# Last chunk of the shared MLP packed into one fill, and moved ahead of the expert tiles in two of four FFN stages

**Trace summary.** One profiled execution on the slowest core, in us unless ns is written; L12 is line 12 of the kernel. 1 busy time (PEld: TensorE's weight loads), 2 busy tenths in 40 slices (PEclk: granted clock), 3 DMA queues, 4 the chain that ended last, 5 costly groups with the idle time before them and its releaser, 6 DMA issues. The chain is left out here.

```text
span 1732.4 us, 28014 instructions
## 1 busy us (share of the span) xinstructions
PE 1471.9 (85%) x10122; PEld 1108.3 (64%) x10128; DVE 917.3 (53%) x1982; ACT 753.5 (43%) x1872; POOL 409.9 (24%) x328
## 2 busy tenths in 40 slices
PE   6999999995798789999899879878886787898597
PEld 4777787874576667767676657665555566533465
DVE  5766665663731846555565564166565315376613
ACT  5565656561333333443434433433443332576242
POOL 2607061210235211110201004520000451100262
PEclk9999999997899999999999989988898898899799
DMA  3002020100612401010000051230003323000523
GB/s 146 28 13 80 2 92 2 55 2 25 224 51 77 143 3 41 1 42 0 12 30 1 1 205 49 80 105 1 1 1 118 115 75 98 1 1 1 184 83 116
DMA packets 42997, 99.90 MB, mean 58 GB/s; under 512 B 7168, under 2 KB 21760, under 8 KB 42752
## 3 DMA queue, kind: packets, MB, share of 16 engines
q1 hardware_dynamic: 32736, 69.85, 11.7%
q0 software_dynamic: 9984, 28.32, 5.0%
q10 hardware_dynamic: 160, 0.13, 0.0%
HBM read 79.93 MB, written 18.35 MB: 57 GB/s over the span
## 5 line engine op out<-in xcount | busy, mean ns | idle before, releaser
L800 DVE TENSOR_TENSOR s_h_e<-s_bank,s_silu_e 128x176 f32<-128x176 f32 x92 | 31.4, 341 | 224.0 <-ACT s_silu_e L595 205.1
L472 PE MATMUL s_bank<-s_expert_w,s_xe 128*128 x368 | 130.5, 479 | 0.8 <-ACT s_xe L589 0.7
L496 PE MATMUL s_bank<-s_expert_w,s_he 88*128 x368 | 98.5, 390 | 30.3 <-ACT s_he L601 30.3
L349 POOL DMA_INDIRECT expert_rows<-s_y,s_to_row x92 | 91.0, 989 | 128.4 <-ACT s_y L607 117.1
L124 POOL TENSOR_SCALAR ln_var<-ln_moments 128x4 f32<-128x4 f32 x16 | 4.1, 258 | 493.2 <-DVE ln_moments L117 369.1
L342 POOL DMA_INDIRECT s_xg<-normed_rows,s_from_row x92 | 90.9, 988 | 120.3 <-DVE s_from_row L720 93.5
L496 PEld LDWEIGHTS s_bank<-s_expert_w,s_he 88*128 88x128 f32 x368 | 68.8, 192 | 62.1 <-issue 43.3
L2526 POOL TENSOR_TENSOR s_w_hi<-s_w_raw,zero 128x1024 fp32r<-128x1024 f32 x25 | 54.8, 2192 | 220.3 <-PE s_memory L80 188.0
L1131 ACT ACTIVATE s_scratch<-s_bank,s_neg_max 128x128 f32<-128x128 f32 (+3 forms) x128 | 67.2, 528 | 89.4 <-DVE s_neg_max L1221 89.4
L1221 DVE TENSOR_REDUCE s_neg_max<-s_bank 128x1 f32<-128x128 f32 (+3 forms) x128 | 59.8, 488 | 74.1 <-PE s_bank L1034 74.0
L78 PE MATMUL s_bank<-xn_t_hi,s_w_hi 128*128 128x512 f32 x208 | 90.4, 435 | 8.9 <-DVE s_earlier L659 6.5
(11 more groups left out here) (383 smaller groups left out, 4283.7 us busy)
## 6 DMA issues: line engine op xcount, KB each, us to landing
s_expert_w<-in_experts SPq DMA_DIRECT2D x32, 608.0 KB, 12.7
s_w_raw<-in_wa_o SPq DMA_DIRECT2D x16, 512.0 KB, 4.3
s_yg<-expert_rows SPq DMA_DIRECT2D x32, 256.0 KB, 4.7
s_raw<-in_shared SPq DMA_DIRECT2D x16, 384.0 KB, 7.3
normed_rows<-s_ln_xn POOLq DMA_DIRECT2D x8, 512.0 KB, 9.2
s_w_raw<-in_wa_k SPq DMA_DIRECT2D x4, 512.0 KB, 3.9
s_w_raw<-in_wa_v SPq DMA_DIRECT2D x4, 512.0 KB, 3.4
s_w_raw<-in_wa_q SPq DMA_DIRECT2D x4, 512.0 KB, 4.8
```

The source lines that it names most:

```text
L349: pool.indirect_dma_start(out=y_rows[:, :], out_offset=bass.IndirectOffsetOnAxis(ap=to_row[:, i:i + 1].bitcast(U32), axis=0), in_=y[:, i % ...
L472: last = pe.matmul(u_bank[i % 2][:, 0:2 * INTER], xe[:, i % 2, x], expert_of(P, i, w), start=c == 0, stop=c == DC - 1, skip_group_check=True)
L496: last = pe.matmul(y_bank[i % 2][:, 0:D], he[0:IHALF, i % 2, h], expert_of(IHALF, i, w), start=c == 0, stop=c == 1, skip_group_check=True)
```

**Old kernel.**

| what | value |
|---|---|
| time, median of 3 runs | 1735.75 us (1730.38 to 1736.9) |
| the profiled execution's own time, its span | 1734.19 us, 1732.4 us |
| busy: PE, DVE, ACT, POOL | 1471.9, 917.3, 753.5, 409.9 us |
| granted TensorE clock over the span | 0.946 |
| granted clock in 1629 to 1633, 1633 to 1637, 1637 to 1641, 1641 to 1645, 1645 to 1649 us (stage 8, end of routing and first tiles) | 1.00, 0.99, 0.50, 0.50, 0.73 |
| granted clock in every 3 us of 546 to 582 us (stage 2, end) | 1.00 |

**Reference program.**

```python
# L0_ffn: shared 704 columns, with a sigmoid gate of its own
shared = _silu_and_mul(x @ shared_gate_up_w.T) @ shared_down_w.T
shared = shared * jax.nn.sigmoid(x @ shared_gate_w.T)
# L1_ffn: shared 176 columns (sw1 gate, sw2 up, sw3 down), no gate of its own
# both: routed part, summed over the experts chosen for a token
h = _silu_and_mul(x @ w13[e].T) @ w2[e].T
combined = combined + w_e[:, None] * h
out = shared + combined
```

**Patch.** Gate and up columns of the last chunk (at most 64 of each) are laid side by side in one block of 128 columns, so that one fill makes both: gate in partitions 0 to 63 of the bank, up in 64 to 127. ScalarE writes the silu of the lower half to partitions 64 to 127, VectorE works on those partitions alone, and `down` contracts over them. In all four FFN stages the last chunk's `up` has 6 matmuls per half of the tokens in place of 12. In stages 6 and 8, `n_first` becomes 2: the last chunk's `up`, `h_of` and `h_low` run between the routing and the tiles, the tail keeps clear_acc and the two `down`, and VectorE's owner list is made after the `h_of` of the last chunk. In stages 2 and 4 the order stays.

```diff
--- before.py
+++ after.py
@@ -215,7 +215,7 @@
 
     n_shared = shared.shape[0]
     early = n_shared > 2
-    n_first = n_shared - 2 if early else 1
+    n_first = n_shared - 2 if early else n_shared
     x_rows, y_rows = scratch
     with ExitStack() as ctx:
         sem = ctx.enter_context(Semaphores(nc, name))
@@ -298,6 +298,10 @@
 
             engine.wait_ge(acc_read, (4 if early else 0) + n + 1)
 
+        def rows_of(n):
+
+            return slice(P // 2, P) if n == n_shared - 1 else slice(0, P)
+
         def halves(n):
             return w_hi[:, n % 3, :], w_lo[:, n % 3, :]
 
@@ -373,7 +377,11 @@
                 pe.wait_ge(raw_lo_done, n + 1)
                 if n:
                     pe.wait_ge(silu_done, 2 * n + half - 1)
+                if n == n_shared - 1:
+                    pe.wait_ge(h_done, 2 * n + half - 1)
                 fill(gate_bank[half], SH_GATE, n, half).then_inc(gate_ready, 1)
+                if n == n_shared - 1:
+                    return
                 if n:
                     pe.wait_ge(h_done, 2 * n + half - 1)
                 fill(up_bank[half], SH_UP, n, half).then_inc(up_ready, 1)
@@ -382,9 +390,10 @@
                 pe.wait_ge(h_lo_done, 2 * n + 2)
                 for t in range(NT):
                     at = slice(t * P, (t + 1) * P)
+                    k = rows_of(n)
                     last = product(pe, acc[t // 2][:, t % 2 * D:(t % 2 + 1) * D],
-                                   (h_hi[:, n % 2, at], h_lo[:, n % 2, at]),
-                                   (w_hi[:, n % 3, SH_DOWN:SH_DOWN + D], w_lo[:, n % 3, SH_DOWN:SH_DOWN + D]),
+                                   (h_hi[k, n % 2, at], h_lo[k, n % 2, at]),
+                                   (w_hi[k, n % 3, SH_DOWN:SH_DOWN + D], w_lo[k, n % 3, SH_DOWN:SH_DOWN + D]),
                                    False, last_of_run)
                     if last_of_run and t % 2 == 1 and t < NT - 1:
                         last.then_inc(acc_ready, 1)
@@ -439,6 +448,9 @@
                 up(1, 0)
                 up(1, 1)
             list_rows()
+            if not early:
+                up(1, 0)
+                up(1, 1)
             pe.wait_ge(rows_known, 1)
             if early:
                 clear_acc()
@@ -527,8 +539,9 @@
 
             pe.wait_ge(xe_done, TILES)
             pe.wait_ge(h_e_done, TILES)
-            up(n_first, 0)
-            up(n_first, 1)
+            if early:
+                up(n_first, 0)
+                up(n_first, 1)
             pe.wait_ge(he_done, TILES)
             pe.wait_ge(y_done, TILES)
             clear_acc()
@@ -570,12 +583,13 @@
                         act.wait_ge(gate_ready, 2 * n + half + 1)
                         if n:
                             act.wait_ge(h_done, 2 * n + half - 1)
-                        act.activation(silu[:, half, :], gate_bank[half][:], ACT.Silu).then_inc(silu_done, 1)
+                        act.activation(silu[rows_of(n), half, :], gate_bank[half][0:P // 2, :] if n == n_shared - 1 else gate_bank[half][:],
+                                       ACT.Silu).then_inc(silu_done, 1)
                     if n >= 2:
                         act.wait_ge(w_used, n - 1)
                     for half in range(NHALF):
                         act.wait_ge(h_done, 2 * n + half + 1)
-                        act.activation(h_hi[:, n % 2, half * HALF:(half + 1) * HALF], h_full[:, half, :],
+                        act.activation(h_hi[rows_of(n), n % 2, half * HALF:(half + 1) * HALF], h_full[rows_of(n), half, :],
                                        ACT.Copy).then_inc(h_hi_done, 1)
                     if 1 <= n and n + 2 < n_shared:
                         high(n + 2)
@@ -634,17 +648,20 @@
 
             def h_of(n, half):
                 dve.wait_ge(silu_done, 2 * n + half + 1)
-                dve.wait_ge(up_ready, 2 * n + half + 1)
+                if n < n_shared - 1:
+                    dve.wait_ge(up_ready, 2 * n + half + 1)
                 if n:
                     dve.wait_ge(h_hi_done, 2 * n + half - 1)
                     dve.wait_ge(h_lo_done, 2 * n + half - 1)
-                dve.tensor_tensor(h_full[:, half, :], up_bank[half][:], silu[:, half, :], ALU.mult).then_inc(h_done, 1)
+                k, up_rows = rows_of(n), (gate_bank if n == n_shared - 1 else up_bank)[half]
+                dve.tensor_tensor(h_full[k, half, :], up_rows[k, :], silu[k, half, :], ALU.mult).then_inc(h_done, 1)
 
             def h_low(n, half):
                 at = slice(half * HALF, (half + 1) * HALF)
                 dve.wait_ge(h_hi_done, 2 * n + half + 1)
                 dve.wait_ge(h_done, 2 * n + half + 1)
-                dve.tensor_tensor(h_lo[:, n % 2, at], h_full[:, half, :], f32(h_hi[:, n % 2, at]),
+                k = rows_of(n)
+                dve.tensor_tensor(h_lo[k, n % 2, at], h_full[k, half, :], f32(h_hi[k, n % 2, at]),
                                   ALU.subtract).then_inc(h_lo_done, 1)
 
             norm.statistics(dve)
@@ -723,14 +740,17 @@
             else:
                 h_of(0, 0)
                 h_of(0, 1)
+                for half in range(NHALF):
+                    h_low(0, half)
+                    h_of(1, half)
             then(dve.tensor_reduce(upto[:], before[:, 1, :, :], AX.X, ALU.add))
             then(dve.tensor_tensor(passed[:], tile_of_expert, upto[:].unsqueeze(1).broadcast_to([P, TILES, N_EXP]),
                                    ALU.is_ge))
             then(dve.tensor_reduce(owner_f[:], passed[:], AX.X, ALU.add))
             dve.tensor_scalar(owner[:], owner_f[:], float(N_EXP - 1), None, ALU.min).then_inc(owner_done, 1)
             if not early:
-                h_low(0, 0)
-                h_low(0, 1)
+                h_low(1, 0)
+                h_low(1, 1)
 
             def shared_run(some):
                 for n in some:
@@ -780,7 +800,8 @@
                     if n == 1:
                         following.moments(dve, 0)
 
-            shared_run(range(1, n_first))
+            if early:
+                shared_run(range(1, n_first))
             if renormalise:
 
                 then(dve.tensor_tensor(row_sum[:], top8[:, :, 0], top8[:, :, 1], ALU.add))
@@ -805,10 +826,11 @@
                     add_shared(b, 1)
             for i in range(TILES):
                 h_of_tile(i)
-            for half in range(NHALF):
-                h_of(n_first, half)
-            for half in range(NHALF):
-                h_low(n_first, half)
+            if early:
+                for half in range(NHALF):
+                    h_of(n_first, half)
+                for half in range(NHALF):
+                    h_low(n_first, half)
             add_tiles(0)
             if early:
                 h_of(n_shared - 1, 0)
@@ -3106,11 +3128,14 @@
     whole = np.zeros((n, P, SH_COLS), np.float32)
     for k in range(n):
         at = slice(k * P, min((k + 1) * P, len(gate)))
-        m = at.stop - at.start
+        m, mixed = at.stop - at.start, k == n - 1
+        assert m <= (P // 2 if mixed else P)
         for c in range(DC):
+            to_up = SH_GATE + c * P + P // 2 if mixed else SH_UP + c * P
             whole[k, :, SH_GATE + c * P:SH_GATE + c * P + m] = gate[at, c * P:(c + 1) * P].T
-            whole[k, :, SH_UP + c * P:SH_UP + c * P + m] = up[at, c * P:(c + 1) * P].T
-        whole[k, :m, SH_DOWN:SH_DOWN + D] = down[at]
+            whole[k, :, to_up:to_up + m] = up[at, c * P:(c + 1) * P].T
+        to_down = P // 2 if mixed else 0
+        whole[k, to_down:to_down + m, SH_DOWN:SH_DOWN + D] = down[at]
     return whole
```

**Predicted.** The prediction took the serial chain before the first tile of stages 6 and 8 as the bound: 3.5 us lost per stage, 7 in all, less 1 us in stages 2 and 4, 6 us: 1741.5 us, range 1735 to 1747.

**Outcome.** Change in run time: +0.46%.

The kernel after takes 1743.21 us in the median of 17 runs; the kernel before, in as many runs beside it, 1735.75 us. The ratio is 1.0046, 95% interval 1.0025 to 1.0066: slower by 7.5 us between the medians, by about 8 us as the ratio has it (interval 4.3 to 11.5 us). The profiled execution took 1741.2 us.

A forecast was written before the change was run, and what follows sets the result against it.

The forecast's parts named there:

- The chain ahead of the tiles: Stages 6 and 8: first tile waits for first product, fills, silu, product and owner list; starts 5 us later per stage.
- What was to come back: Stages 6 and 8: part of the 5 us delay returns through landed gathers and perhaps clock, leaving 3.5 us lost per stage.
- The clock part: Stages 6 and 8: TensorE may come to the tiles at a higher clock; no separate size given.
- the strongest way to the other side: Stages 6 and 8: fills raise clock, first tiles regain nearly all delay, emptier tails give about 1 us per stage: 1732 us.
- The tails: Stages 6 and 8: matmuls taken out lie beside the path, VectorE's adds end later; counted as nothing.
- In stages 2 and 4 the prediction allowed 1 us in all: Packed fill saves 2.8 us of TensorE each, but VectorE waited only 0.52 us: at most about 1 us for both.

**Why the prediction was right.**

**The main cause, as forecast.** The kernel is slower because the last chunk's fill, silu, product and the owner list now stand one behind the other in front of the first tile of stages 6 and 8. From the first gather to the first transposition the traces show 8.85 and 8.26 us in place of 2.91 and 2.85 us, +11.35 us together. With the packing kept and the move alone undone, the gap was 2.88 and 2.94 us again, and the kernel took 1733.8 us, ratio 0.9996 (0.9979 to 1.0013) to the kernel before, against 1.0046 (1.0025 to 1.0066) with the move.

**The chain ahead of the tiles.** The prediction built it from rows: first product, two fills of six matmuls at 0.43 us, silu, product, owner list, first tile about 5 us late. Measured: 5.94 us late in stage 6, 5.41 us in stage 8. In stage 6 the fills held to 0.3 us (5.5 us against 5.2). What the prediction undercounted lies at the end: from the owner list's last operation to the first transposition 0.87 us pass, where it allowed 0.2 us. In the code TensorE waits for the list there and then loads the first tile's expert number from it; with the list made early, the first transposition began 0.15 us after the last product. In stage 8 the chain's length came out almost exactly (8.3 us from the first fill on, forecast and measured), and that was luck: the same 0.86 us stood at the end, but the clock rose within the second fill, so the two fills took 4.65 us in place of 5.2.

Three runs took out one link each. With the packed fill issued ahead of the list of rows, in two free banks, the gap fell to 6.1 us (the kernel took 1736.09 us). With VectorE's owner list put ahead of the last chunk's products it fell to 6.9 us (1737.69 us). With matmuls of zeros that kept TensorE busy, so that the fill ran at full clock, it fell to 6.6 us (1738.96 us). So 2.8 of the 5.9 us added in stage 6 are the fill, with its wait and its clock, and the rest is work of VectorE and ScalarE that no tile needed yet, and the 0.87 us behind the list. How the savings add up was not tried. The TensorE part can be set beside the Trainium skill (TensorE: Matmul & The Clock Gate, "Wait — 56ns, not 53.3ns?"): 426.7 ns from start to start for 512 columns at 1.2 GHz, about 216 ns at 2.4 GHz. The traces agree with the first figure (0.43 us in the kernel after); at full clock the added matmuls of zeros (bf16) were about 0.215 us apart, which agrees with the second, but the fill's own 32-bit matmuls 0.23 us apart.

**What was to come back.** Of the 5 us the prediction took 1.5 us back per stage: both gathers landed, perhaps a higher clock. Measured from the first gather to the first scatter, stage 6 went from 12.25 to 17.63 us and stage 8 from 12.84 to 17.61 us, +5.4 and +4.8 us: 0.6 us per stage came back, not 1.5. This was the mis-sized term. The clock part did not come: behind the fills of stage 6 the granted clock was at 1.00 for most of 4 us (0.92 and 0.94 in the mean of two windows), while TensorE waited 3.45 us for the owner list; the first two transpositions still had it, the first expert matmuls ran at 0.50. In stage 8 it was 0.50 from the first transposition on. With the owner list ahead of the products TensorE waited only 1.50 us, the first tiles ran at 1.00, and the first scatter came 14.4 and 14.2 us after the first gather. That is also why the strongest way to the other side (the fills raise the clock and the tiles win the delay back) did not happen.

**The tails.** The prediction gave the matmuls taken from the tails of stages 6 and 8 no value, since VectorE's adds of the read-back rows end later than they do. Right: last scatter to last shared add went from 18.22 to 18.12 us in stage 6, and in stage 8 to the end from 19.98 to 20.25 us. VectorE, freed of the last chunk, simply waited 11.10 us for the read-back. In stages 2 and 4 the prediction allowed 1 us in all; the tails gained 0.08 and 0.10 us, 0.18 in all, although the wait of 0.52 us for the last fill in stage 2 is gone. The adds there ended 9.50 in place of 9.70 us after they began, and the shared adds behind them gave half of it back.

**The total.** The prediction added 6 us to 1735.75 us (1741.75, which it gave as 1741.5); the medians say 7.5 us, the ratio about 8. That these lie so near to each other is in part luck. With the terms as the traces have them, 5.4 and 4.8 us lost up to the first scatter and 0.2 us gained in stages 2 and 4, the same sum would have come to 10 us; the interval of the measured difference, 4.3 to 11.5 us, holds both sums. In the two profiled executions the span grew by 7.0 us. Between 10 and 7.0 stand differences in stretches whose code is the same: -3.43 us in stage 7, which took anything from 161.25 to 168.76 us in the six traces; -1.37 us ahead of the first gather in stage 4; +2.21 and -1.01 us in the routing of stages 6 and 8. Of these only the +2.21 us recur: all four traces with the moved work have 27.4 to 28.1 us there, the two without it 25.1 and 25.4 us. With one trace of each kernel it stays open how much of the rest is chance.

**What to carry to other kernels.**

Taking work out of a tail is worth something only if that work ends the tail: look which engine finishes last there before moving it (here VectorE's adds ended at 1726.1 us, the last shared matmul at 1723.8). A place where an engine idles is not free if what follows waits for the moved work's results, or for the banks it holds; follow the whole chain (product, fill, silu, product, list) to the first instruction that waits for it, price the matmuls at the clock that the rows show there, and keep what the next phase needs (here the owner list, 1.4 to 2.0 us) ahead of what it does not.

**What the runs showed of the hardware.**

The clock can rise when the work that needed it is already over: in stage 6 after, the 12 matmuls of the fills ran wholly at 0.50, the windows of TensorE's idle time behind them show 0.92 and 0.94, and the first expert matmuls ran at 0.50 again. Ahead of the tiles TensorE idled 3.45 to 3.68 us in both stages of the kernel after and of the one with TensorE kept busy, and 8.19 us with the fill issued ahead of the list of rows; in all of them the first expert matmuls ran at 0.50. With the owner list ahead of the products it idled 1.50 us, and in both stages they ran at 1.00.

In all four traces with the moved work, the load of the router's weights at the start of stage 6 landed 3.9 to 4.0 us after its issue, against 2.1 us in the kernel before and 2.5 us with packing alone; with it the first gather came 27.4 to 28.1 us after the start of the stage in place of 25.1 to 25.4 us. In stage 8 the same load took 1.9 to 2.1 us in all six traces. With packing alone the instructions before this point are the same as in the kernel after; in the four traces with the late load, packets of GpSimd's queue took 5 to 20% of the DMA engines' time in the 4 us behind its issue, in the other two none. Whether that is the cause was not tried and stays open.
